# Attention weights turned by transposing DMA transfers instead of TensorE, their int16-to-bf16 widening split between GpSimd and VectorE

## The chip, the cores and the metric

One core of one Trainium2 chip runs the whole program. The metric is the device time in microseconds (us) of one execution. Before the change it was 3460.03 us, the median of three runs (3454.28 to 3461.16).

## The reference, cut to what matters

The program is four layers of cross attention and feed-forward blocks on a 2048 x 256 stream (32 x 64 tokens of 256 channels). The change touches one of them, the second layer's attention: 16 heads of 16 channels, 2048 queries against 2048 keys, with quantised operands and quantised weights. Per head it computes

```
q, k, v   = projections of the normalised stream and of the context, each rounded to 8-bit steps
scores    = q k^T / sqrt(16)                  # 2048 x 2048 per head
weights   = softmax(scores)                   # then max-scaled: round(255 * w / max w), an integer 0..255
out       = weights v / sum(weights)
x         = x + out Wp + bp
```

The kernel writes exp(scale * score - scale * max + ln 255) straight into int16, so that an integer weight of 0 to 255 comes out of the exponential; the sums of the exponentials are kept beside it and divided out at the end.

## The kernel before, in words

Five engines run five hand-written instruction lists; semaphores join them. The touched part is class Stage2, the second stage of nine. Its loop goes over 256 steps `(h, t)`: head h of 16, and in it query tile t of 16 (128 queries against all 2048 keys). `l_stack0q`, `l_stack0k` (head parity 0, parity 1 likewise) hold one head's queries and keys, the keys split in three bf16 parts, on 96 partitions; SyncE loads them with six DMAs per head (`sync`, L1262 and L1263).

For step n:
- TensorE multiplies one query tile by four blocks of 512 keys (`max_products`, L1358), VectorE takes each block's maximum from PSUM (`maximum`, L1493), then the maximum of the four (L1500) and the bias of the exponential (L1505).
- TensorE makes the same products again, 1024 columns at a time (`score_products`, L1367), and ScalarE takes their exponential into `l_probs_i`, int16, twice per step (`exponentials`, L1572).
- The weights must be turned (keys onto partitions). TensorE does that by 16 transposes of 128 x 128, in two halves (`turn`, L1379), into PSUM banks 6 and 7; VectorE copies the first half and ScalarE the second half to `l_probs_t`, which also widens int16 to bf16 (`copy_first`, L1513; `copy_second`, L1562).
- TensorE multiplies the 16 turned blocks by the values (`weigh`, L1389; 16 columns of output), and VectorE copies the 128 x 16 result out (`copy_raw`, L1519).

The order on each engine is written out by hand: in iteration n TensorE does the maxima of step n, the scores of step n - 1, the first turn of n - 2, the second turn and the weighing of n - 3. VectorE takes what comes in the same order. Banks 6 and 7 are handed round among turns and weighings by the table `self.order`. The next head's stacks are loaded only when all but the last step of the present head have had their scores:

```
if h >= 1:
    n = NT * h - 1
    e.wait_ge(s.score_mm, 2 * n)
```

Ahead of the loop GpSimd clears the four stacks (L1649); the first head's load waits for two of the four. Behind the loop `project_vector` and `project_tensor` divide, project and add to the stream; GpSimd adds `bp` to the stream after the last scores (L1653).

Of the kernel before, what the change touches and what calls it, by code (L numbers as in the profile page):

```python
# [1168 lines left out]
N_PREP = 3  # L1169

# [9 lines left out]
class Stage2:  # L1180
# [4 lines left out]
    def __init__(self, kit, ctx):  # L1185
# [3 lines left out]
                            "prep_turn prep_copy zeroed stack0 stack1 max_mm maximum top bias score_mm weights turn_v turn_a copy_v copy_a "  # L1189
                            "weighed raw last scaled out_turn out_copy out_mm bp added")  # L1190
# [6 lines left out]
        self.ln255 = sbuf("l2_ln255", [P, 1])  # L1197
# [32 lines left out]
        self.probs_i = [sbuf(f"l2_probs_i{i}", [P, N_TOK], I16) for i in range(2)]  # L1230
        self.probs_t = [sbuf(f"l2_probs_t{i}", [P, NT, P], BF16) for i in range(2)]
# [7 lines left out]
        last = len(self.STEPS)  # L1239
        self.order = []  # L1240
        for n in range(last + 3):
            self.order += [(1, n - 3)] if 3 <= n else []
            self.order += [(0, n - 2)] if 2 <= n <= last + 1 else []
            self.order += [(2, n - 3)] if 3 <= n else []
        self.place = {what: u for u, what in enumerate(self.order)}

    def sync(self, e):
        s = self.s
        for buf, view in self.loads:
            e.dma_start(buf, view).then_inc(s.w_in, DMA)  # L1250
        for h in range(NH):
            i, ch, r0 = h % 2, h * HD // P, h * HD % P
            if h == 0:
                e.wait_ge(s.prep_copy, 4 * NT)
# [81 lines left out]
    def attend_tensor(self, e):  # L1336
        n_steps = len(self.STEPS)
        for n in range(n_steps + 3):
            for b in range(NBLK):
# [1156 lines left out]
```

## Time and profile before

| What | us |
|---|---|
| median of three runs | 3460.03 |
| the profiled execution, device time | 3458.99 |
| its span, first to last instruction | 3457.2 |
| first and last instruction of the loop (L1358, L1519) | 619.88 and 1581.03 |
| busy over the span: TensorE / VectorE / ScalarE / GpSimd | 2949.2 / 2284.6 / 1731.5 / 461.0 |
| L1493, the maxima of blocks, x1024 | 688.8 busy, 107.7 idle ahead of them |
| L1572, the exponentials, x512 | 612.4 busy, 19.3 idle ahead of them |
| L1379, the transposes on TensorE, x4096 | 328.5 busy |
| L1513 and L1562, the copies of turned weights, x256 each | 173.0 and 257.5 busy |

Busy times are of the whole span of nine stages; what binds one stage is read from stretches of that stage. Instructions of one engine overlap by a little at their ends, so what one costs its engine is the distance from its start to the next one's start.

### The profile page before, as it was taken

Reading aid. Unit: us, or ns where it says so; the run is one execution under the profiler, and the core shown is the slowest. Engines: PE = TensorE matmul, PEld = TensorE weight load, DVE = VectorE, ACT = ScalarE, POOL = GpSimd, SP = SyncE. Lnnn points to the kernel's source line nnn. Section 1 sums busy time; section 2 is a strip of 40 time slices with the busy share of each in tenths; the row PEclk is TensorE's granted clock in tenths of the full one; section 3 lists DMA queues with packets and bytes.
Section 4 is the critical chain, followed back from the end, with each engine's and each line's share of the span. In section 5 each row is a group of like instructions: output and inputs, shape, how many; then the busy total and the mean of one; then the engine's idle time right before and its main releaser. Section 6 shows DMA issues by size and latency. Waiting matters only on the chain.

```text
span 3457.2 us, 60860 instructions
## 1 busy us (share of the span) xinstructions
PE 2949.2 (85%) x23490; PEld 1844.5 (53%) x23490; DVE 2284.6 (66%) x5142; ACT 1731.5 (50%) x3172; POOL 461.0 (13%) x573
## 2 busy tenths in 40 slices
PE   3999985798989989896699999979489993568999
PEld 1554454455555555554466666656267772324556
DVE  8887238798988989895666666644745557644221
ACT  1545112798988989893466666631033344521110
POOL 4220013100000000001123233210211101400000
PEclk9999999899999999996899999979689996997999
DMA  4331000000000000000200000010223311001000
GB/s 110 73 72 47 8 17 1 10 6 11 6 10 7 6 11 6 11 6 2 119 1 1 1 1 1 1 36 1 42 54 57 59 32 46 1 19 53 7 6 13
DMA packets 105838, 83.83 MB, mean 24 GB/s; under 512 B 11824, under 2 KB 100016, under 8 KB 104560
## 3 DMA queue, kind: packets, MB, share of 16 engines
q1 hardware_dynamic: 105552, 79.94, 9.8%
q8 instruction: 188, 3.08, 0.4%
q14 instruction: 98, 0.80, 0.1%
HBM read 58.16 MB, written 15.47 MB: 21 GB/s over the span
## 4 chain that ended last, share of the span: by engine, by line
PE 73%; DVE 13%; DMA 5%; SPq 3%; issue 2%; POOL 2%; ACT 1%; POOLq 0%; DVEq 0%; ACTq 0%
PE psum L968 10%; PE psum L1358 8%; PE psum L1379 8%; PE psum L1367 7%; PE psum L1763 6%; PE psum L984 6%; PE psum L297 4%; PE psum L1755 3%; PE psum L1800 3%; PE psum L1389 3%; PE psum L278 2%; PE psum L261 2%; DVE l_nmax L347 2%; PE psum L1772 2%; PE psum L1789 2%
## 5 line engine op out<-in xcount | busy, mean ns | idle before, releaser
L1493 DVE TENSOR_REDUCE l_mx<-psum 128x1 f32<-128x512 f32 x1024 | 688.8, 676 | 107.7 <-PE psum L1358 106.8
L1572 ACT ACTIVATE l_probs_i<-psum,l_mx,l_sq 128x1024 int16<-128x1024 f32 x512 | 612.4, 1200 | 19.3 <-PE psum L1367 13.5
L421 ACT ACTIVATE l_probs<-psum 128x512 f32<-128x512 f32 (+1 forms) x512 | 250.9, 541 | 379.2 <-PE psum L281 214.2
L347 DVE TENSOR_REDUCE l_nmax<-psum 128x2 f32<-128x512 f32 (+1 forms) x512 | 293.4, 612 | 124.1 <-PE psum L264 97.1
L1379 PE MATMUL psum<-ident_b,l_probs_i 128*128 128x128 bf16 x4096 | 328.5, 225 | 0.4 <-ACT l_probs_i L1572 0.2
L1379 PEld LDWEIGHTS psum<-ident_b,l_probs_i 128*128 128x128 bf16 x4096 | 266.1, 101 | 82.3 <-DVE l_probs_t L1513 48.0
L1562 ACT CAST l_probs_t<-psum 128x1024 bf16<-128x1024 int16 x256 | 257.5, 1006 | 81.0 <-PE psum L1379 81.0
L968 PE MATMUL psum<-l_yT,l_up 128*128 128x512 f32 (+2 forms) x640 | 287.2, 596 | 1.7 <-issue 0.9
L1902 ACT ACTIVATE l_swapped<-psum,l_cols 64x512 f32<-64x512 f32 x256 | 174.8, 683 | 225.6 <-PE psum L1763 222.4
L1358 PE MATMUL psum<-l_stack0k,l_stack0q 96*128 96x512 bf16 x512 | 204.9, 401 | 47.0 <-DMA l_stack0q<-l_qT 46.4
L1358 PE MATMUL psum<-l_stack1k,l_stack1q 96*128 96x512 bf16 x512 | 203.9, 398 | 42.1 <-DMA l_stack1q<-l_qT 42.1
L1843 DVE SCALAR_TENSOR_TENSOR l_by_cos<-psum,l_cols,l_rope 128x512 f32<-128x512 f32 x128 | 96.0, 750 | 196.1 <-ACT l_swapped L1902 190.5
L261 PE MATMUL psum<-l_k_stack,l_q_stack 96*128 96x256 bf16 (+1 forms) x1024 | 193.7, 273 | 11.0 <-DVE l_nmax L347 6.3
L968 PEld LDWEIGHTS psum<-l_yT,l_up 128*128 128x128 f32 (+2 forms) x640 | 118.8, 187 | 151.8 <-issue 145.3
L278 PE MATMUL psum<-l_q_stack,l_k_stack 99*128 99x256 bf16 (+1 forms) x1024 | 179.1, 265 | 18.0 <-DMA l_q_stack<-l_max_dram 18.0
L1389 PEld LDWEIGHTS psum<-l_v_nat,l_probs_t 128*128 128x128 bf16 x4096 | 140.8, 96 | 66.7 <-issue 5.8
L1513 DVE CAST l_probs_t<-psum 128x1024 bf16<-128x1024 int16 x256 | 173.0, 676 | 3.2 <-PE psum L1379 3.0
L1367 PE MATMUL psum<-l_stack0k,l_stack0q 96*128 96x512 bf16 x512 | 159.9, 395 | 0.2 <-ACT l_probs_i L1572 0.2
L1367 PE MATMUL psum<-l_stack1k,l_stack1q 96*128 96x512 bf16 x512 | 156.6, 388 | 0.0
L278 PEld LDWEIGHTS psum<-l_q_stack,l_k_stack 99*128 99x128 bf16 x1024 | 90.9, 99 | 112.4 <-issue 55.0
L297 PE MATMUL psum<-l_probs,l_vtm 128*32 128x256 f32 (+1 forms) x2048 | 150.4, 365 | 0.0
L984 PE MATMUL psum<-l_down,l_hT 128*128 128x256 f32 (+2 forms) x640 | 145.2, 384 | 0.0
(353 smaller groups left out, 5359.6 us busy)
## 6 DMA issues: line engine op xcount, KB each, us to landing
l_q_stack<-l_parts_dram SPq DMA_DIRECT2D x192, 64.0 KB
l_k_stack<-l_parts_dram SPq DMA_DIRECT2D x192, 64.0 KB
l_parts_dram<-l_parts0q SPq DMA_DIRECT2D x16, 192.0 KB, 2.0
l_parts_dram<-l_parts0k SPq DMA_DIRECT2D x16, 192.0 KB, 4.5
l_parts_dram<-l_parts1q SPq DMA_DIRECT2D x16, 192.0 KB, 2.0
l_parts_dram<-l_parts1k SPq DMA_DIRECT2D x16, 192.0 KB, 4.6
x_res<-x SPq DMA_DIRECT2D x4, 512.0 KB, 5.5
ctx_nat<-ctx SPq DMA_DIRECT2D x4, 512.0 KB, 8.8
```

Of the source, the lines that this page charges most:

```text
L261: m = e.matmul(o, q_stack[0:MAX_ROW, j, h * P:(h + 1) * P], k_stack[0:MAX_ROW, j, l0:l0 + w], start=True, stop=self.band is None)
L278: m = e.matmul(o, k_stack[0:MAX_ROW + 3, j, h * P:(h + 1) * P], q_stack[0:MAX_ROW + 3, j, l0:l0 + w], start=True, stop=self.band is None)
L297: m = e.matmul(out[32 * g:32 * g + 32, what * D + l0:what * D + l0 + w], lhs, pr[:, g % 2, h * w:(h + 1) * w], start=quad == 0 and h == 0 ...
L347: e.tensor_reduce(self.nmax[i][:, 2 * j:2 * j + 2], self.kit.bank(u % 2)[:, 0:2 * self.width].rearrange("p (h l) -> p h l", h=2), AX.X, AL ...
L968: m = e.matmul(o, self.ups[w][:, ch, i * P:i * P + r], self.yT[:, ch, b * BANK:(b + 1) * BANK], start=ch == 0, stop=ch == DC - 1)
L984: m = e.matmul(self.kit.bank(6 + t % 2)[:, 0:D], self.hT[b % 2][0:self.rows[k], k, i * P:(i + 1) * P], self.down_w[0:self.rows[k], k, :], ...
L1358: e.matmul(self.kit.bank(u % 2), self.stacks[h % 2][0][0:KR, t * P:(t + 1) * P], self.stacks[h % 2][1][0:KR, b * BANK:(b + 1) * BANK], sta ...
L1367: m = e.matmul(self.kit.bank(2 + 2 * (u % 2) + b), self.stacks[h % 2][0][0:KR, t * P:(t + 1) * P], self.stacks[h % 2][1][0:KR, half * HALF ...
L1379: m = e.transpose(vb[:, j * P:(j + 1) * P], self.probs_i[n % 2][:, at:at + P].bitcast(BF16), self.kit.ident_b)
L1493: e.tensor_reduce(self.mx[:, n % 4, b:b + 1], self.kit.bank(u % 2), AX.X, ALU.max).then_inc(s.maximum, 1)
L1562: e.copy(self.probs_t[n % 2][:, 8:16, :].rearrange("p a n -> p (a n)"), self.kit.bank(6 + self.place[1, n] % 2).bitcast(I16)).then_inc(s.c ...
L1572: e.activation(self.probs_i[n % 2][:, half * HALF:(half + 1) * HALF], self.kit.psum[:, (2 + 2 * (u % 2)) * BANK:(4 + 2 * (u % 2)) * BANK], ...
```

## The change

It replaces the turn on TensorE by one transposing DMA per step, issued by SyncE, from `l_probs_i` to a new int16 tile `l_probs_x` (128 x 16 x 128). GpSimd (`widen`) casts blocks 0 to 7 of it to bf16 and VectorE (`widen_rest`) blocks 8 to 15. There are four buffers of each of the three tiles (RING) and weighing comes five iterations after the maxima (LATE), where it was three. All 16 results of a head now lie side by side in one PSUM bank and are copied out once per head. SyncE issues the next head's loads after the third step's transfer. The bias takes ln 255 as an immediate. GpSimd adds `bp` one tile per head, in the loop. ScalarE has only the exponentials left.

```diff
+RING = 4
+LATE = 5
     def sync(self, e):
-            if h < 2:
-                e.wait_ge(s.zeroed, 2 * (i + 1))
-            if h >= 1:
-                n = NT * h - 1
-                e.wait_ge(s.score_mm, 2 * n)
+        e.wait_ge(s.prep_copy, 4 * NT)
+        e.wait_ge(s.zeroed, 4)
+        self.load_head(e, 0)
+        for n, (h, t) in enumerate(self.STEPS):
+            e.wait_ge(s.weights, 2 * n + 2)
+            if n >= RING:
+                e.wait_ge(s.whole, n - RING + 1)
+                e.wait_ge(s.whole_v, n - RING + 1)
+            e.dma_start_transpose(self.probs_x[n % RING], self.probs_i[n % RING]).then_inc(self.crossed(n), DMA)
+            if t == 2 and h + 1 < NH:
+                self.load_head(e, h + 1)
     def attend_tensor(self, e):
-                if b == 2 and 2 <= n <= n_steps + 1:
-                    self.turn(e, n - 2, 0)
-                if b == 0 and 3 <= n <= n_steps + 2:
-                    self.turn(e, n - 3, 1)
-            if n >= 3:
-                self.weigh(e, n - 3)
+            if n >= LATE:
+                self.weigh(e, n - LATE)
     def weigh(self, e, n):
-            m = e.matmul(self.kit.bank(6 + u % 2)[:, 0:HD], self.probs_t[n % 2][:, j, :],
+            m = e.matmul(self.kit.bank(6 + h % 2)[:, t * HD:(t + 1) * HD], self.probs_t[n % RING][:, j, :],
     def attend_vector(self, e):
+                if b == 2 and LATE - 1 <= n < n_steps + LATE - 1:
+                    self.widen_rest(e, n - LATE + 1)
-                if b == 2 and 2 <= n <= n_steps + 1:
-                    self.copy_first(e, n - 2)
-            if n >= 3:
-                self.copy_raw(e, n - 3)
+            if n > LATE and self.STEPS[n - LATE - 1][1] == NT - 1:
+                self.copy_raw(e, self.STEPS[n - LATE - 1][0])
     def shift(self, e, n, part):
-            e.tensor_scalar(m[:, 5:6], m[:, 4:5], self.neg_sq[:, t, h:h + 1], self.ln255[:, 0:1],
+            e.tensor_scalar(m[:, 5:6], m[:, 4:5], self.neg_sq[:, t, h:h + 1], LN255,
+    def widen_rest(self, e, n):
+        e.wait_ge(self.crossed(n), DMA * (n // RING + 1))
+        if n >= RING:
+            e.wait_ge(s.weighed, n - RING + 1)
+        e.tensor_copy(self.probs_t[n % RING][:, 8:16], self.probs_x[n % RING][:, 8:16]).then_inc(s.whole_v, 1)
     def scalar(self, e):
-            if 3 <= n <= n_steps + 2:
-                self.copy_second(e, n - 3)
     def exponentials(self, e, n, half):
-                e.wait_ge(s.turn_a, n - 1)
+                e.wait_ge(self.crossed(n), DMA * (n // RING))
     def gpsimd(self, e):
-        e.wait_ge(s.score_mm, 2 * len(self.STEPS))
-        for t in range(NT):
-            e.tensor_tensor(x[:, t, :], x[:, t, :], self.bp_row, ALU.add).then_inc(s.bp, 1)
+        for n, (h, t) in enumerate(self.STEPS):
+            self.widen(e, n)
+            if t == 8:
+                e.tensor_tensor(x[:, h, :], x[:, h, :], self.bp_row, ALU.add).then_inc(s.bp, 1)
+    def widen(self, e, n):
+        e.wait_ge(self.crossed(n), DMA * (n // RING + 1))
+        if n >= RING:
+            e.wait_ge(s.weighed, n - RING + 1)
+        e.tensor_copy(self.probs_t[n % RING][:, 0:8], self.probs_x[n % RING][:, 0:8]).then_inc(s.whole, 1)
```

VectorE's list for one step in the middle of the loop, before. The names in brackets are the semaphores waited for: `max_mm` is a product of TensorE, `turn_v` the first half of the turn, `weighed` a weighing.

```order
L1493 TENSOR_REDUCE l2_mx<-psum 128x1 [waits l2_weights,l2_max_mm]
L1500 TENSOR_REDUCE l2_mx<-l2_mx 128x1 [waits l2_maximum]
L1493 TENSOR_REDUCE l2_mx<-psum 128x1 [waits l2_max_mm]
L1505 TENSOR_SCALAR l2_mx<-l2_mx,l2_neg_sq,l2_ln255 128x1 [waits l2_top]
L1493 TENSOR_REDUCE l2_mx<-psum 128x1 [waits l2_max_mm]
L1513 CAST l2_probs_t0<-psum 128x1024 [waits l2_weighed,l2_turn_v]
L1493 TENSOR_REDUCE l2_mx<-psum 128x1 [waits l2_max_mm]
L1519 COPY l2_raw<-psum 128x16 [waits l2_weighed]
```

The same step in the changed kernel (`crossed1` is the landing of the transfer into buffer 1):

```order
L1476 TENSOR_REDUCE l2_mx<-psum 128x1 [waits l2_weights,l2_max_mm]
L1483 TENSOR_REDUCE l2_mx<-l2_mx 128x1 [waits l2_maximum]
L1476 TENSOR_REDUCE l2_mx<-psum 128x1 [waits l2_max_mm]
L1486 TENSOR_SCALAR l2_mx<-l2_mx,l2_neg_sq 128x1 [waits l2_top]
L1476 TENSOR_REDUCE l2_mx<-psum 128x1 [waits l2_max_mm]
L1494 CAST l2_probs_t1<-l2_probs_x1 128x1024 [waits l2_weighed,l2_crossed1]
L1476 TENSOR_REDUCE l2_mx<-psum 128x1 [waits l2_max_mm]
```

The cast keeps its place ahead of the fourth maximum, but its source is now SBUF and what it waits for is a DMA; the small copy is gone from the step.

SyncE's list, at the start of the loop, in the changed kernel (`l2_probs_i0` are the weights, `whole` and `whole_v` the two casts):

```order
L1259 DMA_TRANSPOSE l2_probs_x0<-l2_probs_i0 128x16x128 [waits l2_weights]
L1259 DMA_TRANSPOSE l2_probs_x1<-l2_probs_i1 128x16x128 [waits l2_weights]
L1259 DMA_TRANSPOSE l2_probs_x2<-l2_probs_i2 128x16x128 [waits l2_weights]
L1269 DMA l2_stack1k<-l2_kT 16x2048
L1270 DMA l2_stack1q<-l2_qT 16x2048
...
L1259 DMA_TRANSPOSE l2_probs_x3<-l2_probs_i3 128x16x128 [waits l2_weights]
L1259 DMA_TRANSPOSE l2_probs_x0<-l2_probs_i0 128x16x128 [waits l2_whole_v,l2_whole,l2_weights]
```

The six loads of the next head, which stood behind a wait for nearly the whole present head, stand behind the transfer of its third step; each transfer from the fifth on waits for both casts of the step four before.

## Rows read from the trace of the kernel before

**Rows 1.** Busy by stretch: us, PE, PEld, DVE, ACT, POOL (times), clock, DMA, GB/s

```profile
540.00:600.00 60.00, 40.20 (x266) 32.17 (x266) 56.18 (x212) 18.40 (x60) 28.96 (x55) 0.97 0.00 1
...
1140.00:1200.00 60.00, 54.68 (x635) 33.85 (x632) 53.26 (x129) 53.06 (x81) 0.00 (x0) 0.94 0.05 9
```

**Rows 2.** Timeline of one step: start us, us, engine, line, operation

```profile
1199.33 0.67 DVE L1493 TENSOR_REDUCE l_mx<-psum 128x1 f32<-128x512 f32 x1
1199.44 1.21 ACT L1572 ACTIVATE l_probs_i<-psum,l_mx,l_sq 128x1024 int16<-128x1024 f32 x1
...
1199.93 0.67 DVE L1513 CAST l_probs_t<-psum 128x1024 bf16<-128x1024 int16 x1
...
1200.52 0.67 DVE L1493 TENSOR_REDUCE l_mx<-psum 128x1 f32<-128x512 f32 x1
...
1200.65 0.62 PE L1379 MATMUL psum<-ident_b,l_probs_i 128*128 128x128 bf16 x8
1201.12 0.15 DVE L1519 COPY l_raw<-psum 128x16 f32<-128x16 f32 x1
1201.20 0.67 DVE L1493 TENSOR_REDUCE l_mx<-psum 128x1 f32<-128x512 f32 x1
...
1201.72 0.20 ACT L1572 ACTIVATION_READ_ACCUMULATOR l_probs_i<-psum,l_mx,l_sq 128x1 f32 x1
1201.80 0.14 DVE L1500 TENSOR_REDUCE l_mx<-l_mx 128x1 f32<-128x4 f32 x1
...
1201.86 0.67 DVE L1493 TENSOR_REDUCE l_mx<-psum 128x1 f32<-128x512 f32 x1
...
1202.46 0.26 DVE L1505 TENSOR_SCALAR l_mx<-l_mx,l_neg_sq,l_ln 128x1 f32<-128x1 f32 x1
...
1202.64 0.67 DVE L1493 TENSOR_REDUCE l_mx<-psum 128x1 f32<-128x512 f32 x1
```

**Rows 3.** The page's groups: busy, mean ns, idle before, releaser

```profile
L1493 DVE TENSOR_REDUCE l_mx<-psum 128x1 f32<-128x512 f32 x1024 | 688.8, 676 | 107.7 <-PE psum L1358 106.8
```

**Rows 4.** Timeline where one head ends and the next begins

```profile
1032.41 0.51 SPq L1262 DMA_DIRECT2D l_stack1k<-l_kT  x1
...
1036.36 0.59 SPq L1263 DMA_DIRECT2D l_stack1q<-l_qT  x1
1038.80 0.61 PE L1358 MATMUL psum<-l_stack1k,l_stack1q 96*128 96x512 bf16 x1 [6.03 <-DMA l_stack1q<-l_qT]
```

**Rows 5.** Groups by line, VectorE and GpSimd: prices near the new operations

```profile
L1471 DVE CAST l_q_int<-l_wholeq 128x256 bf16<-128x256 int16 x16 | 3.5, 220 | 0.0
...
L1418 DVE TENSOR_SCALAR l_sv<-l_sv 128x1 f32<-128x1 f32 x2 | 0.3, 154 | 0.1
...
L1643 POOL CAST l_k_parts<-l_tmp 128x256 bf16<-128x256 f32 x16 | 6.3, 396 | 1.0
```

**Rows 6.** Timeline ahead of the loop: VectorE beside GpSimd

```profile
569.95 0.67 POOL L1645 TENSOR_TENSOR l_k_parts<-l_tmp,l_k_parts 128x256 bf16<-128x256 f32 x1
...
570.11 0.54 DVE L1462 TENSOR_SCALAR l_neg_sq<-l_sq 128x16 f32<-128x16 f32 x1
```

**Rows 7.** The same line over the program: ns least/median/most, first and last start

```profile
L1462 DVE TENSOR_SCALAR l_neg_sq<-l_sq x16: 109/545/547, 547.7 to 604.2; 128x16 f32<-128x16 f32 x16
```

**Rows 8.** DMA queue in 60 to 120 us, then 1620 to 1680: packets, MB, share

```profile
q1 hardware_dynamic: 8849, 4.26, 34.8%
...
q1 hardware_dynamic: 3600, 10.38, 44.5%
```

**Rows 9.** DMA issues: times, KB each, median us from issue to landing

```profile
ident<-c_ident SPq DMA_DIRECT2D x1, 64.0 KB, 1.8
```

**Rows 10.** Timeline of the loop's beginning and end

```profile
613.98 1.80 POOL L1649 MEMSET l_stack1q<- 96x2048 bf16 x1
...
619.88 1.01 PE L1358 MATMUL psum<-l_stack0k,l_stack0q 96*128 96x512 bf16 x2 [10.25 <-DMA l_stack0q<-l_qT]
...
1581.03 0.17 DVE L1519 COPY l_raw<-psum 128x16 f32<-128x16 f32 x1 [2.46 <-PE psum L1389]
```

More of the change, by code:

```diff
@@ L1188, in __init__ @@
         self.s = kit.semaphores("l2", "steps roots w_in turns copies_a copies_v v_mm v_bias v_step v_turn prep_mm prep split "
-                            "prep_turn prep_copy zeroed stack0 stack1 max_mm maximum top bias score_mm weights turn_v turn_a copy_v copy_a "
-                            "weighed raw last scaled out_turn out_copy out_mm bp added")
+                            "prep_turn prep_copy zeroed stack0 stack1 max_mm maximum top bias score_mm weights copy_v copy_a "
+                            "crossed0 crossed1 crossed2 crossed3 whole whole_v weighed raw scaled out_turn out_copy out_mm bp added")
         self.qT = sbuf("l2_qT", [P, DC, N_TOK], BF16)
@@ L1238, in __init__, with crossed @@
         self.STEPS = [(h, t) for h in range(NH) for t in range(NT)]
[L1239 to L1245, printed above, removed]
+    def crossed(self, n):
+        s = self.s
+        return (s.crossed0, s.crossed1, s.crossed2, s.crossed3)[n % RING]
     def sync(self, e):
@@ L1337, in attend_tensor @@
         n_steps = len(self.STEPS)
-        for n in range(n_steps + 3):
+        for n in range(n_steps + LATE):
             for b in range(NBLK):
@@ L1370, in score_products @@
         m.then_inc(s.score_mm, 1)
[L1372 to L1380 removed]
     def weigh(self, e, n):
         s, (h, t) = self.s, self.STEPS[n]
[L1384 to L1387 removed]
+        if t == 0 and h >= 2:
+            e.wait_ge(s.raw, h - 1)
+        e.wait_ge(s.whole, n + 1)
+        e.wait_ge(s.whole_v, n + 1)
         for j in range(NT):
[L1389 removed]
+            m = e.matmul(self.kit.bank(6 + h % 2)[:, t * HD:(t + 1) * HD], self.probs_t[n % RING][:, j, :],
                          self.v_nat[:, j, h * HD:(h + 1) * HD], start=j == 0, stop=j == NT - 1)
         m.then_inc(s.weighed, 1)
[L1393 to L1402 removed]
     def vector(self, e):
@@ L1476, in attend_vector @@
         n_steps = len(self.STEPS)
-        for n in range(n_steps + 3):
+        for n in range(n_steps + LATE + 1):
             for b in range(NBLK):
@@ L1548, in scalar @@
         n_steps = len(self.STEPS)
-        for n in range(n_steps + 3):
-            if 3 <= n <= n_steps + 2:
-                self.copy_second(e, n - 3)
-            if 1 <= n <= n_steps:
-                self.exponentials(e, n - 1, 0)
-                self.exponentials(e, n - 1, 1)
-        self.project_scalar(e)
-    def copy_second(self, e, n):
-        s = self.s
-        e.wait_ge(s.turn_a, n + 1)
-        if n >= 2:
-            e.wait_ge(s.weighed, n - 1)
-        e.copy(self.probs_t[n % 2][:, 8:16, :].rearrange("p a n -> p (a n)"),
-               self.kit.bank(6 + self.place[1, n] % 2).bitcast(I16)).then_inc(s.copy_a, 1)
+        for n in range(n_steps):
+            self.exponentials(e, n, 0)
+            self.exponentials(e, n, 1)
+        self.project_scalar(e)
     def exponentials(self, e, n, half):
```

70 lines of the change are left out of this document (20 added, 50 removed).

## The prediction

> **What bounds the kernel now.** I read the busy times by stretch first. In the loop VectorE and ScalarE are each busy for some 53 of 60 us, TensorE for 54.7 [rows 1], so shares alone don't say which one sets the pace. The timeline of one step does [rows 2]. On VectorE every instruction starts before the one ahead of it has quite ended, and the pattern returns after 1202.64 - 1199.33 = 3.31 us with no gap: the distances from start to start are 0.60 for a maximum (four times 2.40), 0.59 for the cast from PSUM, 0.08 for the small copy, 0.06 for the maximum of four and 0.18 for the bias, and these add up to 3.31. VectorE is therefore full. ScalarE has two exponentials, 1199.44 to 1201.92 with the last sum, 2.48 us, and a cast besides.
>
> The second loss is at the change of heads. The page's groups say that VectorE idled 106.8 us ahead of its maxima, waiting for TensorE's products [rows 3]. The timeline of one such change shows why: the loads of the new head are issued from 1032.41 on, the last at 1036.36, and TensorE sits 6.03 us until they land [rows 4]. There are 15 changes, so some 7 us each.
>
> The loop as a whole runs from 619.88 to 1581.20, 961.3 us [rows 10]. Of that 256 x 3.31 = 847.4 is steps, 106.8 changes of heads, and 7.1 the ends.
>
> **The change, part by part.**
>
> *Earlier loads.* The six DMAs of the next head are issued after the third step's transfer, 12 steps (over 35 us) before they are needed, against some 7 us from their first issue to the first product [rows 4]. I take all of the 106.8 us as gone. The loads now stand in SyncE's queue ahead of the fourth step's transfer, which waits up to 1036.95 - 1032.41 = 4.5 us for them, once a head; the slack below nearly covers that. Left over: 0 to 15 x 0.5 us; I take 0.
>
> *VectorE's step.* The four maxima and the maximum of four stay: 2.46. The bias loses one of two pointer operands; with two it takes 0.26 [rows 2], an operation of that size without any takes 0.154 [rows 5]; half of the difference makes 0.13 of the 0.18. The small copy of 0.08 goes, and one larger copy per head is at most 0.35 / 16 = 0.02. The cast's source is now SBUF. The nearest row is a cast from int16 to bf16 in SBUF, 256 columns in 0.220 us; taking 0.154 as what an instruction costs at any size, the slope is 0.26 ns a column [rows 5] and 1024 columns take 0.42 us, 0.34 from start to start. The bound from above is the PSUM cast's 0.59. In sum 2.46 + 0.13 + 0.02 + 0.34 = 2.95 us, up to 3.20.
>
> *TensorE* loses 16 transposes per step, two groups like the one of 0.62 us [rows 2]. Its busy time falls from about 3.0 to 1.8 us per step, so it follows VectorE. Its clock was at 0.97 in a stretch in which it was busy for 40 of 60 us [rows 1]; were it at the lower level throughout, twice 1.8 is 3.6 us, which is still under the break-even below. *ScalarE* keeps 2.48 us and waits for the bias.
>
> *GpSimd's cast* of 1024 columns: 256 take 0.396 [rows 5], so at most four times that, 1.58; at least 0.396 + 768 columns at a memset's 1.80 / 2048 [rows 10], 1.07. I take 1.3. That fits a step, and its 16 additions of bp, one a head, stand in GpSimd's idle time.
>
> *The transfer.* No row shows a transposing DMA, so I bound it by other transfers. In one stretch 8849 packets of 481 bytes took 34.8% of 16 engines in 60 us, 37.8 ns each; in another 3600 packets of 2883 bytes took 118.7 ns each [rows 8]. A line through both is 21.6 ns a packet and 0.0337 ns a byte. A step's 512 KB as pieces of 4 KB occupy the 16 engines for 1.28 us, as 2048 pieces of 256 bytes (128 columns of one row, the unit of the new tile) for 3.87 us. From issue to landing 64 KB took 1.8 us [rows 9]; 448 KB more add 0.97 us at the byte rate alone, 2.8 in all, and up to 5.7 with small pieces. I take the side of the bytes, because most of this trace's traffic is of packets of 481 bytes and more, and 3.0 us to land. The Trainium skill ("DMA: Bandwidth & Descriptors", Latency and other measured facts) gives 261 GB/s for one transposing kernel; by it an estimate is 2.0 us per transfer, and the sum would stay as it is.
>
> *What waits for the transfer.* Counted from the start of iteration n + 1, step n's bias ends at 1.47 and its weights at 3.98. VectorE wants the landed block at 1.99 in iteration n + 4, three steps on: with 2.95 us steps 6.9 us for the transfer, against 3.0. TensorE's weighing is later still. A wait on VectorE would hold back the fourth maximum and, behind that, the products.
>
> *GpSimd beside VectorE.* This is the term against the change. Ahead of the loop a scalar operation of VectorE on 16 columns starts at 570.11 beside a GpSimd instruction of 569.95 to 570.62 and ends at 570.65, with it [rows 6]; the same line takes 109 ns at best and 545 in the median [rows 7]. So a VectorE operation from SBUF to SBUF can be held until GpSimd is done. The new cast is of that kind. GpSimd starts when the transfer lands: 3.98 + 3.0 - 2 x 2.95 = 1.08 us into VectorE's step, and would end at 2.38, 0.39 after VectorE comes to its cast. Each us by which the step grows brings GpSimd forward by two, so the wait settles at a third: 0.13. With a landing of 2.6 us it is nothing, at 3.9 it is 0.43, and later than that GpSimd comes after VectorE's cast and it is nothing again. The Trainium skill ("SBUF — State Buffer", Who interferes with whom) has the rule: the two engines share one pair of ports, and a VectorE instruction in a two-port mode and a GpSimd instruction shut each other out for a whole instruction. The trace agrees by the 545 against 109 ns above; without the rule the sum would be 33 us lower.
>
> *The ends.* The first load waits for four memsets, not two: 2 x 1.80 = 3.6 us later [rows 10]. Behind the last maximum come bias, exponentials, landing, cast, weighing and copy, about as long as the 9 us of now: 0.
>
> *Sum.* 256 x (2.95 + 0.13) = 788.5, and 7.1 + 3.6 at the ends, 799.2 us against 961.3: 162.1 less. The profiled execution took 3458.99 (span 3457.2), 1 us under the median, so the time comes to **3297 us**. Break-even is a step of (961.3 - 10.7) / 256 = 3.71 us.
>
> **The rivals.**
>
> *The transfer sets the step (slower).* It decides once a transfer takes longer than about 3 us of the 16 engines or of SyncE's queue, and loses once that is over 3.71. At 3.87 the loop is 256 x 3.87 + 10.7 = 1001.4, 40 us longer: 3499 us. If SyncE is the one held, six loads of 4.5 us per head add 0.28 a step: 3571. For it speaks that the upper row bound lies beyond break-even, and that one queue carries all of it in order; an ordinary issue takes SyncE 0.51 to 0.59 us [rows 4]. Against it: packets of half a KB cost 37.8 ns, and the buffers hide latency, if not throughput. The Trainium skill ("DMA: Bandwidth & Descriptors", the table on earlier chips under Why a DMA increments its semaphore by 16 and not by 1) lists 262,144 sequencer cycles for 8,192 tiles moved from SBUF to SBUF, 32 each. By it, if a step is 128 tiles, an estimate at its 1.2 GHz is 3.4 us of SyncE, with the loads 3.7 a step, just at break-even; no row here shows it.
>
> *GpSimd holds the bias too (faster, less so).* If the one-column bias can be shut out as well, then GpSimd, landing ahead of it, delays it to its own end. By the same reckoning the wait is (3.0 - 1.88) / 2 = 0.56, the step 3.51, the time 3407. For it: the held rows are scalar operations like this one. Against: they have 16 columns, this one has one. A transfer of 3.4 to 3.7 us, or TensorE at its lower clock, ends in the same place.
>
> *The cast is no faster from SBUF.* The step is 3.20 before any wait and about 3.3 with it: 3350. This lies within my own case.
>
> **How the numbers follow.** The forecast, VectorE setting a step of 2.95 to 3.38 us (3264 to 3374), has 0.50. Steps of 3.38 to 3.69, by the second rival, have 0.21, and are still faster. The transfer as the bound with more than 3.74 us has 0.25. For a step that happens to fall beside break-even I leave 0.04. A difference of 0.2%, 7 us, is about what can be told from no change here. So faster 0.71, same 0.04, slower 0.25. The range reaches from 3250, a step of 2.90 (the bias without any pointer cost and a slightly quicker cast), to 3580, just past the transfer bound with its loads at 3571; slower transfers, some 0.13, are left out. The first two cases alone would be 3250 to 3450.
>
> **What would show it.** Right: VectorE without gaps in mid-loop, a period of 3.0 to 3.2 us, its cast from SBUF near 0.42 us or stretched to GpSimd's end, no idle ahead of L1476 at a change of heads. Wrong: VectorE waiting ahead of L1494 for the transfer, or ScalarE ahead of its exponentials; landings spaced by more than 3.1 us; SyncE's issue of a transfer taking over 2.5 us; GpSimd's cast longer than a step; TensorE's clock near half in the loop.

## The result and the profile after

The median went from 3458.89 us (four runs, 3454.28 to 3461.16) to 3505.81 (four runs, 3504.18 to 3509.99): a ratio of 1.0139, interval 1.0122 to 1.0157. The change made the kernel slower by 46.9 us, where 162 less were forecast. The profiled execution took 3509.99 us (span 3508.2). Of one kernel below (e12) the executions lie in two groups, so its times are given one by one.

From the page of the changed kernel: TensorE's clock and the DMA engines' share in 40 slices of 88 us (the loop lies in slices 8 to 19), then groups with busy time, mean ns, idle time ahead and its releaser.

```profile
PEclk9999998655555555555799999979689996997999
DMA  4331000566666666663300000010133211001000
...
L1476 DVE TENSOR_REDUCE l_mx<-psum 128x1 f32<-128x512 f32 x1024 | 696.1, 687 | 184.5 <-PE psum L1361 183.0
...
L1630 POOL CAST l_probs_t<-l_probs_x 128x1024 bf16<-128x1024 int16 x256 | 268.5, 1049 | 728.0 <-DMA l_probs_x<-l_probs_i 728.0
...
L1361 PE MATMUL psum<-l_stack0k,l_stack0q 96*128 96x512 bf16 x512 | 267.0, 608 | 22.6 <-DMA l_stack0q<-l_qT 13.8
```

Against [rows 3], VectorE's idle ahead of its maxima is 184.5 us instead of 107.7, and it waits for TensorE. It is no longer the changes of heads: of L1361's own idle a load ended 13.8 us, once, ahead of the loop. What changed is what one product takes. Busy times by stretch (columns as in [rows 1]: PE, PEld, DVE, ACT, POOL, clock, DMA share, GB/s):

```profile
634.00:655.00 21.00, 16.86 (x120) 6.60 (x120) 19.93 (x47) 17.27 (x29) 6.49 (x6) 0.94 0.95 195
660.00:720.00 60.00, 59.72 (x381) 24.45 (x379) 49.17 (x109) 40.41 (x64) 16.49 (x17) 0.50 0.67 144
...
1140.00:1200.00 60.00, 59.23 (x363) 23.73 (x362) 50.20 (x109) 39.84 (x62) 16.28 (x16) 0.50 0.63 141
```

The granted clock is 1.2 GHz (0.50) in every stretch from 660 us to the loop's end. At that level TensorE is busy for 59 of 60 us and the others wait, as the timeline of a step shows:

```profile
1199.18 1.06 PE L1370 MATMUL psum<-l_stack1k,l_stack1q 96*128 96x512 bf16 x2
...
1199.60 0.42 DVE L1494 CAST l_probs_t<-l_probs_x 128x1024 bf16<-128x1024 int16 x1
...
1200.03 0.62 PE L1383 MATMUL psum<-l_v_nat,l_probs_t 128*128 128x16 bf16 x16
...
1200.50 1.01 PE L1361 MATMUL psum<-l_stack1k,l_stack1q 96*128 96x512 bf16 x2
...
1201.13 0.69 DVE L1476 TENSOR_REDUCE l_mx<-psum 128x1 f32<-128x512 f32 x1 [0.51 <-PE psum L1361]
...
1201.31 1.06 PE L1370 MATMUL psum<-l_stack1k,l_stack1q 96*128 96x512 bf16 x2
...
1202.16 1.06 PE L1361 MATMUL psum<-l_stack1k,l_stack1q 96*128 96x512 bf16 x2
...
1202.84 0.69 DVE L1476 TENSOR_REDUCE l_mx<-psum 128x1 f32<-128x512 f32 x1 [0.23 <-PE psum L1361]
...
1203.02 1.06 PE L1370 MATMUL psum<-l_stack1k,l_stack1q 96*128 96x512 bf16 x2
```

TensorE's starts follow each other without a gap: 0.85 for scores, 0.47 for the weighing, 0.81, 0.85 and 0.86 for maxima, scores and maxima, 3.84 us a step. The loop, from its first product at 625.33 to its last copy at 1628.23, is 1002.9 us against 961.2 in [rows 10]: 41.7 more. It also starts 5.45 us later, which makes 47 in all.

The clock was not low from the start. It was 1.00 from 634 us on, and this stands ahead of the fall (timelines of SyncE's queue, VectorE, GpSimd and TensorE):

```profile
640.56 0.59 SPq L1269 DMA_DIRECT2D l_stack1k<-l_kT  x1
...
644.45 0.59 SPq L1270 DMA_DIRECT2D l_stack1q<-l_qT  x1
...
648.72 0.38 PE L1361 MATMUL psum<-l_stack0k,l_stack0q 96*128 96x512 bf16 x1
...
649.25 0.43 DVE L1494 CAST l_probs_t<-l_probs_x 128x1024 bf16<-128x1024 int16 x1 [0.93 <-DMA l_probs_x<-l_probs_i]
...
650.33 0.39 PE L1361 MATMUL psum<-l_stack0k,l_stack0q 96*128 96x512 bf16 x1 [1.24 <-DVE l_mx L1476]
...
652.65 0.59 PE L1361 MATMUL psum<-l_stack0k,l_stack0q 96*128 96x512 bf16 x1
```

The early loads go out between 640.56 and 645.04; the transfer of the fourth step stands behind them. VectorE's cast waits 0.93 us for its block, so TensorE gets its next bank late and stands still for 1.24 us. Some 2 us later, from 652.65 on, a product takes 0.59 us and more instead of 0.39. That this wait is what lost the clock is only suggested by the order of the two; the experiments test it.

### The profile page after: what moved, and what is told of

The parts are those of the page before. It is cut to its first block, busy times and chain, and to the rows that moved or that the text cites. A ratio compares the mean times of both kernels' runs of the same rounds, so it can differ in the third digit from the quotient of the medians.

```text
span 3508.2 us, 52422 instructions
## 1 busy us (share of the span) xinstructions
PE 3057.5 (87%) x19394; PEld 1696.3 (48%) x19394; DVE 2254.3 (64%) x4902; ACT 1539.3 (44%) x2916; POOL 729.7 (21%) x828
## 4 chain that ended last, share of the span: by engine, by line
PE 46%; issue 22%; DVE 13%; POOL 10%; DMA 5%; SPq 2%; ACT 1%; POOLq 0%; DVEq 0%; ACTq 0%
PE psum L968 10%; POOL l_probs_t L1630 8%; PE psum L1740 6%; PE psum L984 6%; PE psum L297 3%; PE psum L1777 3%; PE psum L1732 3%; PE psum L278 2%; DVE l_nmax L347 2%; PE psum L1749 2%; PE psum L1766 2%; PE psum L261 2%; DMA l_max_dram<-l_nmaxt 1%; SPq L497 1%; DVE ln_stats L98 1%
## 5 line engine op out<-in xcount | busy, mean ns | idle before, releaser
L1476 DVE TENSOR_REDUCE l_mx<-psum 128x1 f32<-128x512 f32 x1024 | 696.1, 687 | 184.5 <-PE psum L1361 183.0
L1630 POOL CAST l_probs_t<-l_probs_x 128x1024 bf16<-128x1024 int16 x256 | 268.5, 1049 | 728.0 <-DMA l_probs_x<-l_probs_i 728.0
L1361 PE MATMUL psum<-l_stack0k,l_stack0q 96*128 96x512 bf16 x512 | 267.0, 608 | 22.6 <-DMA l_stack0q<-l_qT 13.8
L1361 PE MATMUL psum<-l_stack1k,l_stack1q 96*128 96x512 bf16 x512 | 269.9, 621 | 3.1 <-DVE l_mx L1476 1.8
L1370 PE MATMUL psum<-l_stack1k,l_stack1q 96*128 96x512 bf16 x512 | 271.5, 634 | 0.1
L1370 PE MATMUL psum<-l_stack0k,l_stack0q 96*128 96x512 bf16 x512 | 265.0, 620 | 0.4 <-ACT l_probs_i L1541 0.4
L1383 PEld LDWEIGHTS psum<-l_v_nat,l_probs_t 128*128 128x128 bf16 x4096 | 171.5, 110 | 143.8 <-issue 135.6
L1383 PE MATMUL psum<-l_v_nat,l_probs_t 128*128 128x16 bf16 x4096 | 158.2, 177 | 5.9 <-POOL l_probs_t L1630 5.9
L1934 POOL TENSOR_TENSOR l_q<-l_by_cos,l_swapped 128x512 f32<-128x512 f32 x64 | 81.4, 1272 | 383.3 <-DVE l_swapped L1822 383.3
L297 PE MATMUL psum<-l_probs,l_ones_m 128*32 128x256 f32 (+1 forms) x2048 | 144.3, 353 | 0.0
```

The costliest lines, as they stand in the source:

```text
L297: m = e.matmul(out[32 * g:32 * g + 32, what * D + l0:what * D + l0 + w], lhs, pr[:, g % 2, h * w:(h + 1) * w], start=quad == 0 and h == 0 ...
L1361: e.matmul(self.kit.bank(u % 2), self.stacks[h % 2][0][0:KR, t * P:(t + 1) * P], self.stacks[h % 2][1][0:KR, b * BANK:(b + 1) * BANK], sta ...
L1370: m = e.matmul(self.kit.bank(2 + 2 * (u % 2) + b), self.stacks[h % 2][0][0:KR, t * P:(t + 1) * P], self.stacks[h % 2][1][0:KR, half * HALF ...
L1383: m = e.matmul(self.kit.bank(6 + h % 2)[:, t * HD:(t + 1) * HD], self.probs_t[n % RING][:, j, :], self.v_nat[:, j, h * HD:(h + 1) * HD], s ...
L1476: e.tensor_reduce(self.mx[:, n % 4, b:b + 1], self.kit.bank(u % 2), AX.X, ALU.max).then_inc(s.maximum, 1)
L1630: e.tensor_copy(self.probs_t[n % RING][:, 0:8], self.probs_x[n % RING][:, 0:8]).then_inc(s.whole, 1)
```

## The experiments

The first theory, A, was that TensorE with less to do is granted half its clock. The first four kernels set it against the transfers themselves (B) and against another bound at any clock (C). The times of e1, e4, e7, e10 and e11 are medians of four executions, those of e13 to e17 of two; the four of e12 are given one by one, and the others are of one.

**e1 (16 transposes per step put back), e7 (8 per step), e5 (16 per step in every second head).** The change, with 4, 2 or 4 behind each of the four products for a maximum (in e5 the condition is `h % 2 == 0`):

```diff
                     self.max_products(e, n, b)
+                    self.fill(e, n, 4)
...
+    def fill(self, e, n, count):
+        h = self.STEPS[n][0]
+        if True:
+            vb = self.kit.bank(6 + h % 2).bitcast(BF16)
+            for j in range(count):
+                at = (4 + j % 4) * P
+                e.transpose(vb[:, at:at + P], self.qT[:, 0, 0:P], self.kit.ident_b)
```

> The changed kernel with 16 transposes per step put back on TensorE (four behind each product for a maximum, of data that nobody reads, into unused columns of banks 6 and 7); the transposing transfers stay. Theory A, the changed loop is slow because TensorE with less to do is granted half its clock: the granted clock of the loop rises from 0.50 to over 0.9, VectorE is full again with a step of 2.95 to 3.15 us instead of 3.87, and the time falls by 256 x 0.75 to 0.9 us, to 3280 to 3320 us. Theory B, the transposing transfers themselves hold the clock down: it stays at 0.50, the 16 transposes (80 ns each at 0.94 before, so some 150 ns at 0.50) come on top, and the time goes over 3800 us. Theory C, transfers, port or latencies would set the step at any clock: the clock may rise, but the time stays over 3450 us and an engine waits for transfers or for GpSimd.

Measured: 3338.61 us, ratio to the kernel before 0.967 (0.9654 to 0.9686). More work on TensorE made the changed kernel 167 us faster. C falls: with the transfers, the casts and their latencies as they were, 3339 us was possible. So does B in its plain form, as the transfers run here at a higher rate than in the changed kernel:

```profile
1140.00:1200.00 60.00, 58.09 (x736) 38.38 (x735) 58.81 (x132) 45.45 (x75) 19.90 (x20) 1.00 0.87 168
```

**e2 (no transposing transfers, no transposes).** The casts read `l_probs_i` as it is, so the weights are not turned; the exponentials wait for the two casts instead of a transfer. Cut to what matters:

```diff
-            e.dma_start_transpose(self.probs_x[n % RING], self.probs_i[n % RING]).then_inc(self.crossed(n), DMA)
...
-        e.wait_ge(self.crossed(n), DMA * (n // RING + 1))
+        e.wait_ge(s.weights, 2 * n + 2)
```

> The changed kernel without its transposing transfers: the casts read the weights unturned, so the turning of the weights is left out of what is computed; nothing is put in its place. Theory A (TensorE's own lack of work): the clock stays at 0.50 in the loop, the step at 3.7 to 3.9 us, the time at 3470 to 3510 us. Theory B (the transfers hold the clock down): the clock goes back over 0.9 and the time under 3330 us. Theory C (transfers set the step): the time falls under 3350 us, whatever the clock.

Measured: 3261.41 us, and the clock:

```profile
1140.00:1200.00 60.00, 50.36 (x487) 22.07 (x484) 60.00 (x143) 50.55 (x83) 21.70 (x21) 1.00 0.04 8
```

Theory A falls. TensorE does per step exactly what it does in the changed kernel, is busy for 50 of 60 us, and keeps 2.4 GHz. VectorE is full, with steps of 2.92 to 2.96 us, which is the forecast's 2.95.

**e3 (late loads in the changed kernel), e4 (early loads in the kernel before).** One line each: `t == NT - 2` for `t == 2` in `sync`, and `score_mm` at `2 * NT * (h - 1)` for a head's last step in the kernel before.

> The changed kernel with the next head's six loads put back to the end of a head (behind the transfer of its step 14 instead of step 2). If the early loads brought what was forecast, 15 stalls of some 7 us come back: 3508 + 105 = 3613 us, at most 3640. If the changed kernel's stall is hidden otherwise, under 3550 us. A further possibility: the stall lets the clock rise again for a while, as it was 1.00 at the start of the loop; then part of the 105 us is given back.

> The kernel before with the early loads alone (a head's six loads wait only until the head two before it has had its scores); transposes stay on TensorE. Forecast as its own term: 107 us less, 3345 to 3365 us, the clock of the loop 0.94 or more. If the 0.94 was due to the stalls at changes of heads, the clock is 1.00 between them. If the stalls only move (to SyncE's queue or the next wait), the time stays over 3420 us.

Measured: e3 3619.16 us, 113 more than the changed kernel; e4 3355.15 us, ratio 0.9718 (0.9701 to 0.9735), 98.6 less than the kernel before. The early loads by themselves bring what was forecast. In e4 the clock is 1.00 in every stretch read from 634 us on.

Neither transfers nor missing transposes alone lower the clock. Theory D took their place: this loop runs at either level. Held up once, it drops to 1.2 GHz; there the products fill TensorE, and it does not come back.

> The changed kernel with the 16 added transposes per step in heads 0, 2, 4, ... only. Theory A (lack of work on TensorE) and theory B (the transfers) each fell with the first four runs: without the transfers, and with no transposes, the clock was 1.00; with the transfers and the transposes it was 1.00 too. Theory D, a latch: the loop without transposes holds the full clock as long as TensorE is not held up; one long gap (1.24 us at 650 us in the changed kernel, behind a late transfer) drops it, and at half the clock this loop never gets it back, where the loop with transposes does. Under D the clock is 1.00 in every even head, and odd heads begin at 1.00 and stay there until a gap comes, many of them to their end: time 3330 to 3420 us. Theory E, no latch: the loop with transfers and without transposes loses the clock every time, within some 15 us, gap or not. Under E every odd head is at 0.50 nearly throughout: time about half way between 3339 and 3508, or 3420 us and up.

Measured: 3381.14 us. By stretches of about a head, the clock was 0.90 to 1.00 where transposes were added. In the eight heads between them it was 0.61, 1.00, 0.79, 0.95, 0.61, 0.94, 0.72 and 0.68: sometimes kept for a whole head, sometimes lost in the middle. In the second head it went like this; the second block is the timeline ahead of the fall, on GpSimd, VectorE and TensorE:

```profile
680.00:685.00 5.00, 4.34 (x47) 1.99 (x46) 5.00 (x13) 3.83 (x7) 1.62 (x2) 1.00 0.66 147
685.00:690.00 5.00, 3.99 (x33) 1.68 (x30) 4.34 (x9) 3.49 (x7) 1.51 (x2) 0.67 0.90 203
690.00:695.00 5.00, 5.00 (x28) 1.92 (x27) 4.07 (x10) 3.22 (x6) 1.57 (x2) 0.50 0.64 133
```

```profile
684.42 1.04 POOL L1639 CAST l_probs_t<-l_probs_x 128x1024 bf16<-128x1024 int16 x1 [0.77 <-DMA l_probs_x<-l_probs_i]
...
684.53 1.21 DVE L1503 CAST l_probs_t<-l_probs_x 128x1024 bf16<-128x1024 int16 x1
...
686.40 0.39 PE L1370 MATMUL psum<-l_stack1k,l_stack1q 96*128 96x512 bf16 x1 [1.01 <-DVE l_mx L1485]
```

This time it was the other wait: VectorE's cast, 0.42 us alone, takes 1.21 beside GpSimd's. In the sixth head it was again a cast that waited for a transfer behind the loads (1.01 us, TensorE's gap 1.31).

**e6 (e2 with late loads).** No transfers, no transposes, but TensorE stands still at each change of heads.

> No transposing transfers (the turning is left out of what is computed) and no transposes, with the six loads of a head put back to the head's end, so that TensorE stands still for some 6 us at each of 15 changes. Theory D (latch): the clock is 1.00 until the first change of heads, falls there to 0.50 and stays there to the end of the loop, with a step of 3.7 to 3.9 instead of 2.92 us: 3261 + 240 x 0.8 to 0.95 + 15 x 7 = 3560 to 3600 us. Without a latch (the clock comes back after each gap, as in the kernel before): 3261 + 105 + 15 x 2 = 3366 to 3400 us.

Measured: 3578.36 us. The gap at the first change, and the clock before and long after it:

```profile
679.86 1.03 PE L1357 MATMUL psum<-l_stack1k,l_stack1q 96*128 96x512 bf16 x2 [7.04 <-DMA l_stack1q<-l_qT]
```

```profile
640.00:660.00 20.00, 16.08 (x150) 6.97 (x150) 20.00 (x49) 16.45 (x29) 7.62 (x9) 1.00 0.00 1
...
900.00:960.00 60.00, 53.49 (x332) 21.68 (x331) 43.46 (x99) 35.84 (x57) 15.28 (x15) 0.50 0.04 8
```

No transfer is needed for the fall, only a gap. In the kernel before, a gap of 6.03 us [rows 4] takes the clock down as well, but with 16 transposes a step it comes back:

```profile
1039.00:1042.00 3.00, 3.00 (x16) 1.70 (x15) 1.63 (x4) 1.35 (x2) 0.00 (x0) 0.50 0.00 0
...
1044.00:1050.00 6.00, 6.00 (x80) 4.02 (x79) 5.33 (x15) 5.73 (x9) 0.00 (x0) 0.93 0.00 0
```

> The changed kernel with 8 added transposes per step (two behind each product for a maximum) instead of 16. If the clock holds, TensorE has 0.65 us less per step; VectorE was full with 16 (step 3.21 us), so the gain is small: 3325 to 3340 us. If 8 are too few, the clock falls and TensorE at 0.50 has 8 x 150 ns more: step 4.4 to 5 us, over 3650 us. A mixed clock gives something between.

Measured: 3325.61 us, ratio 0.9626 (0.9602 to 0.9651); with 8 transposes the clock is 0.97 to 1.00 in the longer stretches read. One of them holds the clearest case in the changed loop itself: a late transfer leaves TensorE a gap of 1.97 us, the clock falls, and some 4 us later it is back and stays.

```profile
902.24 0.39 PE L1370 MATMUL psum<-l_stack1k,l_stack1q 96*128 96x512 bf16 x1 [1.97 <-DVE l_mx L1485]
```

```profile
902.00:907.00 5.00, 4.76 (x37) 2.61 (x37) 3.90 (x11) 2.59 (x4) 2.94 (x4) 0.66 0.99 221
907.00:912.00 5.00, 4.79 (x59) 2.80 (x58) 5.00 (x13) 3.68 (x7) 1.70 (x2) 1.00 0.58 131
```

**e9 (six buffers, `RING = 6`, `LATE = 7`).** This takes the late transfers away and leaves GpSimd's holds.

> The changed kernel with six sets of weight buffers instead of four, and both casts and the weighing two steps later, so that a transfer behind the six loads of a head is no longer late for VectorE's cast. No transposes added. In the run with added transposes in even heads the clock fell behind gaps of TensorE of 1.01 us (a cast of VectorE held by GpSimd) and 1.31 us (a cast that waited for the transfer behind the loads). Theory D with late transfers as the cause of the long gaps: the clock stays at 1.00, VectorE sets a step of 3.0 to 3.25 us, time 3270 to 3340 us. Theory D with GpSimd's holds alone sufficient: the clock is 1.00 at first, falls at a cast of VectorE of 1.2 us or more and stays low; time between 3340 and 3510 us, by where it falls. Theory E (no gap needed): 0.50 from about 655 us on, 3490 to 3510 us.

Measured: 3475.01 us. At 650 us no transfer is late any more, but GpSimd's cast is there:

```profile
649.24 1.04 POOL L1630 CAST l_probs_t<-l_probs_x 128x1024 bf16<-128x1024 int16 x1 [6.79 <-DMA l_probs_x<-l_probs_i]
...
649.31 1.25 DVE L1494 CAST l_probs_t<-l_probs_x 128x1024 bf16<-128x1024 int16 x1
...
651.22 0.39 PE L1361 MATMUL psum<-l_stack0k,l_stack0q 96*128 96x512 bf16 x1 [1.05 <-DVE l_mx L1476]
```

The clock is 0.68 in the stretch from 650 to 655 us and 0.50 after it. So the holds alone suffice. In e3, with four buffers and no loads ahead of the transfer, it went the same way: a cast of 1.22 us at 650.3, a gap of 1.01, a clock of 1.00 up to 652 us and 0.50 from 653 on. Unlike elsewhere, the clock came back twice in e9 without any help, at 747 and at 1338 us, and fell again behind casts of 1.20 and 1.22 us held by GpSimd:

```profile
735.00:745.00 10.00, 10.00 (x70) 4.32 (x69) 8.00 (x18) 7.31 (x12) 2.17 (x3) 0.50 0.66 151
745.00:755.00 10.00, 8.57 (x74) 3.53 (x72) 9.49 (x23) 7.50 (x12) 3.03 (x3) 0.88 0.68 153
```

TensorE had been busy for 56.7 of the 57 us ahead of the first return; but in e6 it was busy for 61 of 61 us (884.5 to 945.5) and in the changed kernel for 99.8 of 100 (1400 to 1500), and the clock did not return. Why it came back here is open.

**e8 and e12 (all 2048 columns widened by GpSimd).** `widen_rest` goes, `widen` casts all 16 blocks.

> The changed kernel with all 2048 columns widened by GpSimd (1.04 us for 1024, so 2.1 us) and none by VectorE; no transposes added. VectorE's step would be 2.92 - 0.40 = 2.5 us, ScalarE's 2.5 us. Theory D: as no cast of VectorE waits for a late transfer or for GpSimd, the gap that dropped the clock is gone; TensorE's work of some 2.5 us per step at full clock fills the step, the clock stays near 1.00 and the time falls to 3160 to 3220 us. If the clock falls all the same, TensorE sets the step as in the changed kernel, 3.8 us: 3480 to 3510 us. If GpSimd also holds VectorE's small operations: step up to 3.3 us, 3340 us.

> The kernel with all widening on GpSimd once more, timed against the kernel before. By one look 3251 us, ratio 0.942. Theory D (the clock stays as long as no cast of VectorE holds up the products) expects every execution near 3250 us, clock 1.00 in the loop, none near 3480 us. If the clock were a matter of luck in this loop, some executions would lie 30 to 250 us higher.

Measured: e8 3251.31 us, clock 1.00 in the loop, above the 3160 to 3220 expected, as VectorE waits 73 us in all for TensorE's products. The four executions of e12 took 3254.84, 3261.92, 3490.15 and 3490.87 us; the first two had a mean clock of 0.93 over the span, the others 0.80. D's expectation of none near 3480 missed: without VectorE's cast the loop still has both levels. Only executions at 1.00 were profiled, so what tipped the other two isn't seen.

**e10 and e11 (e8 with another order on TensorE; six buffers, `LATE = 6`).** e10 spreads scores and weighing over the gaps between the four products for the maxima; e11 puts half of the weighing behind each pair of scores:

```diff
                 if b % 2 == 1 and 1 <= n <= n_steps:
                     self.score_products(e, n - 1, b // 2)
-            if n >= LATE:
-                self.weigh(e, n - LATE)
+                if b % 2 == 1 and n >= LATE:
+                    self.weigh(e, n - LATE, b // 2)
```

> A version that may beat both: all widening on GpSimd (3251 us in one look, TensorE's clock 1.00 in the loop, VectorE idle 73 us ahead of its maxima because a product for a maximum queued behind scores and weighing), with TensorE's scores and weighing spread over the four gaps between the products for the maxima, six buffers, weighing one step later. If VectorE's 2.5 us, or ScalarE's 2.5, then set the step: 256 x 0.3 us less than 3251, 3170 to 3190 us. If SyncE's issue (2.46 us for a transfer there) sets it with the loads, 2.75 us a step: 3220 us. If the clock falls after all: over 3450 us.

> All widening on GpSimd, with the weighing of a step split into two halves of 8 products, one behind each pair of score products, instead of all 16 behind the second pair; six buffers, weighing one step later. In the run with all widening on GpSimd, VectorE waited 0.22 to 0.28 us once per step for a product queued behind scores and all 16 weighings (0.83 us). If that queue is the loss: half of the weighing, 0.2 us, leaves it, the step goes from 2.87 to 2.70 us, the time from 3251 to 3200 or 3215 us. If ScalarE's exponentials with their wait for the bias set the step: 3245 to 3260 us. If SyncE's transfers (2.4 us each there) set it: no change either.

Measured: e10 3266.33 us, no gain over e8: the scores now stand ahead of a product for a maximum and wait there for ScalarE's exponentials (86 us of TensorE's idle in the loop). e11 3210.61 us, ratio 0.9254 (0.9233 to 0.9275): the fastest here, 295 us below the changed kernel. VectorE is full in it, with steps of 2.68 to 2.70 us:

```profile
1140.00:1200.00 60.00, 55.28 (x540) 27.86 (x537) 59.59 (x136) 55.27 (x89) 44.25 (x26) 1.00 0.98 204
```

**e13 to e17: one gap on purpose, in e11.** The extra work is one maximum on VectorE that nobody reads; e15 and e17 add 16 transposes per step (as in e1, eight behind each of the first two products) in steps 144 to 159 alone.

```diff
+                if n == 128 and b == 2:
+                    e.tensor_reduce(self.held, self.qT[:, 0, 0:2048], AX.X, ALU.max)
```

> The kernel with all widening on GpSimd and split weighing (3211 us, clock 1.00 in the loop, step 2.68 us), with a single extra maximum of 1024 columns that nobody reads on VectorE, at step 128 of 256, ahead of a block's maximum: TensorE's next product waits about 1.1 us longer, once. Theory D (one long gap is enough, and the loop without transposes does not get the clock back): the clock is 1.00 for the first half and 0.50 for the second, with a step of 3.84 us there: 3211 + 128 x 1.16 = 3360 us, 3340 to 3365. Without a latch: 3211 to 3216 us, the clock 1.00 but for some 10 us.

> The same with 512 columns, a hold of about 0.6 us, once at step 128. In the run with transposes in even heads, gaps of TensorE of 0.91 us and less were not followed by a fall, gaps of 1.01 and 1.31 us were. If that carries over: no fall, 3211 to 3215 us. If any hold tips this loop: 3340 to 3365 us, as with the long one.

> The hold of 1024 columns at step 128, and 16 transposes per step put back on TensorE in steps 144 to 159 alone (eight behind each of the first two products for a maximum, of data that nobody reads). Theory D (with transposes the clock comes back, as behind the changes of heads in the kernel before, and then the loop holds it without them): 0.50 from step 128 to about step 146, then 1.00 to the end: 3211 + 18 to 22 steps x 1.2 us = 3232 to 3240 us, to 3260 if it comes back late. If the transposes do not bring it back: 3360 us and some 20 more. If the clock comes back with them and falls again behind them: between the two, with 0.50 after step 160.

Measured with 1024, 512 and 1024 columns: 3205.32, 3207.02 and 3212.20 us, no fall. The hold of 1024 took 1.21 us but left TensorE a gap of 0.84 only, so it tested a shorter gap than meant. With 2048 columns:

> The best version (3211 us) with a single extra maximum of 2048 columns that nobody reads on VectorE at step 128. The one of 1024 columns took 1.21 us and left TensorE a gap of 0.84 us, and nothing followed; this one takes some 2.3 us and leaves about 1.9. Theory D (one long gap is enough, and the loop without transposes does not get the clock back): 1.00 before, 0.50 from there on for most or all of the second half, with a step of 3.84 us: up to 3211 + 128 x 1.16 = 3360 us. Without a latch, or if gaps are not what drops the clock: 3205 to 3216 us.

> The same hold of 2048 columns at step 128, and 16 transposes per step put back in steps 144 to 159 alone. Theory D with a return by transposes: 0.50 from step 128 to about step 146, then 1.00 to the end: 3211 + 18 to 22 steps x 1.2 us = 3232 to 3240 us. If the transposes do not bring the clock back: 3360 to 3385 us. If the hold does not drop the clock at all: 3212 us, as with 1024 columns.

e16 measured 3353.35 us, 143 more than e11, for one operation of 2.27 us:

```profile
976.85 2.27 DVE L1464 TENSOR_REDUCE l_held<-l_qT 128x1 f32<-128x2048 bf16 x1
...
979.78 0.39 PE L1361 MATMUL psum<-l_stack0k,l_stack0q 96*128 96x512 bf16 x1 [1.90 <-DVE l_mx L1477]
```

```profile
970.00:975.00 5.00, 4.59 (x47) 2.37 (x46) 4.96 (x13) 4.59 (x9) 3.58 (x2) 1.00 0.92 208
...
980.00:985.00 5.00, 4.79 (x28) 2.04 (x28) 3.78 (x10) 2.59 (x4) 4.27 (x3) 0.56 0.82 183
...
1300.00:1400.00 100.00, 100.00 (x626) 45.71 (x625) 72.63 (x159) 67.37 (x104) 50.72 (x29) 0.50 0.71 145
```

e17, the same with the transposes for 16 steps, measured 3233.88 us:

```profile
1034.32 1.04 PE L1362 MATMUL psum<-ident_b,l_qT 128*128 128x128 bf16 x8
...
1035.42 0.61 PE L1362 MATMUL psum<-ident_b,l_qT 128*128 128x128 bf16 x8
```

```profile
1030.00:1035.00 5.00, 5.00 (x41) 2.64 (x39) 3.29 (x8) 3.67 (x5) 1.90 (x1) 0.50 0.62 141
1035.00:1040.00 5.00, 5.00 (x65) 3.47 (x64) 3.80 (x10) 2.98 (x7) 2.92 (x2) 0.98 0.48 108
...
1120.00:1180.00 60.00, 55.22 (x537) 27.77 (x535) 59.59 (x135) 55.28 (x91) 42.91 (x25) 1.00 1.01 202
```

Both executions of e16 took 3353 us, those of e17 3230 and 3237. One gap of this length is enough; the loop then stays at 0.50 to its end. The first group of eight transposes still takes 1.04 us, the second 0.61, and when they end the loop keeps 1.00 by itself. That is shown by adding and taking away one thing at a time.

## Why the prediction was wrong

**The step that failed** is TensorE's: "so it follows VectorE", and "twice 1.8 is 3.6 us, which is still under the break-even". Two things in it were wrong.

*That the loop keeps its clock.* The forecast read 0.97 in a stretch of 40 of 60 us busy, ahead of the loop [rows 1], as a sign that less work is harmless. For the even pace of e2, at 50 of 60, that holds. But the transposes did a second thing, which no term had: they brought the clock back behind the changes of heads in the kernel before, so that its stretch in the middle of the loop stood at 0.94 [rows 1]. Without them a fall lasts, mostly to the loop's end (e6, e16; e9 came back twice).

*The price at the lower clock.* The timeline of the changed kernel at full clock gives 0.22 us per product for a maximum, 0.43 per pair of scores and 0.41 for a weighing: 4 x 0.22 + 2 x 0.43 + 0.41 = 2.15 us, not 1.8.

```profile
647.66 0.39 PE L1361 MATMUL psum<-l_stack0k,l_stack0q 96*128 96x512 bf16 x1 [0.22 <-DVE l_mx L1476]
647.88 0.59 PE L1370 MATMUL psum<-l_stack0k,l_stack0q 96*128 96x512 bf16 x2
...
648.31 0.55 PE L1383 MATMUL psum<-l_v_nat,l_probs_t 128*128 128x16 bf16 x16
...
648.72 0.38 PE L1361 MATMUL psum<-l_stack0k,l_stack0q 96*128 96x512 bf16 x1
```

The forecast took the transposes off by their busy length, 2 x 0.62. In the kernel before, the next product starts 0.60 us after one group's start and 0.45 after the other's, so less than that was freed. At 1.2 GHz the step is 3.84, less than twice 2.15 because the weighing grows only from 0.41 to 0.47, but over the break-even of 3.71 us. (3.84 - 3.71) x 256 = 33 us slower; the forecast's VectorE step of 3.08 would have been 0.63 us under it. "TensorE's clock near half in the loop" stood among the prediction's signs of a wrong forecast, but among the rivals the lower clock had only the place of one that is still faster.

**What lost the clock**, by e3, e5 and e9, were two terms priced by their own length. The loads ahead of the fourth step's transfer were "0 to 15 x 0.5 us; I take 0", and GpSimd's holds 0.13 us a step. As waits both were about right: VectorE waited 7.7 us in all for transfers, and its cast takes 529 ns in the mean against 0.42 alone, 0.11 a step, though not as a steady wait: the median is 0.42, the longest 1.29. As gaps of TensorE they cost the clock.

**Right** were: the early loads, 107 us (98.6 in e4, 113 in e3); VectorE's step without the hold, 2.95 (2.92 to 2.96 in e2); its cast, 0.42 us (0.42); the hold by GpSimd, which the Trainium skill's rule ("SBUF — State Buffer", Who interferes with whom) describes and the cast of 1.25 us beside GpSimd's 1.04 confirms.

**Off, without consequence:** GpSimd's cast took 1.05 us, just under the lower bound of 1.07. The transfer landed in 3.7 us (median), not 3.0, which the four buffers hide: TensorE's weighing waited 5.9 us for GpSimd in all. The forecast took "the side of the bytes", 1.28 us of the 16 engines; the transfers went as small packets, some 2080 a step, and took some 2.4 to 2.6 us (a share of 0.63 of 3.84 us here, 0.98 of 2.68 in e11), between its two bounds. The loop began 5.45 us later, not 3.6.

**The rivals.** The sign of the first was right, its mechanism was not, and that its 3499 us is near the measured 3506 is luck: the transfer does not set the step. The range holds the measured time only because it reached out to this rival. Of SyncE's issue, a transfer took 1.56 to 3.45 us, 1.6 in the middle, and in e11 a step of 2.7 us passes through the same queue. The Trainium skill ("DMA: Bandwidth & Descriptors", Why a DMA increments its semaphore by 16 and not by 1) lists the cycles from which the prediction's estimate of 3.4 us was worked out; the runs differ, and they decide. The second rival did not come: the bias takes 0.20 us in the changed kernel, 0.21 at most, so GpSimd does not hold it; its step of 3.51 us is also short of the measured 3.84.

Had the clock held, the forecast of 3297 us would have been 29 to 42 us low (e7 and e1, with the transposes' own cost in them).

## What to carry to other kernels

Work that is taken off TensorE may have been keeping its clock: before removing it, price the loop at 1.2 GHz from rows at that level, and ask whether a stalled loop gets back. If no row shows the loop coming back after a gap, treat every wait on the path that feeds TensorE as able to cost the rest of the loop, not its own length. The best kernel here (e11) came from taking the cast off VectorE, which shortens its step and ends the holds, and from splitting the weighing between the products: 115 us under e7, which keeps the clock by added transposes instead. How much of it is the shorter step and how much the evener feed was not separated.

## What was not expected of the hardware

- The same loop has two lasting paces: 2.68 us a step at a clock of 1.00 and 3.84 at 0.50, and a single wait can choose between them (e16: 143 us for one operation of 2.27 us).
- TensorE busy for 100 of 100 us at 0.50 is not given the higher level (e16), while with eight transposes among the same products it has it again within about 1 us (e17). Why the transposes do what the products do not stays open.
- The length of a gap alone does not tell the fall: in e9 gaps of 1.00 and 0.96 us, at 805 and 821 us, were not followed by one, a gap of 0.99 at 828 us was. In e5 a gap of 0.91 us at 796 us was not followed by a fall, gaps of 0.91 at 1115 and 0.87 at 1454 were, within 1.5 us; the expectation of e14, by which gaps of 0.91 us and less had no fall behind them in that run, misread it. What decides there, and what tipped two executions of e12, stays open.
- A transposing transfer of 512 KB is cut into some 2080 packets (532,480 more than in e2, over 256 steps); in e11 they ran at 204 GB/s with the 16 engines' share at 0.98, so that in that kernel the DMA engines are about as full as VectorE.
